# A two-layer decoder on one core: set-up and tail reordered, SiLU in one instruction, four program orders refitted

### What does this kernel compute?

```python
def silu(x): return x * sigmoid(x)
for x in batch:                                  # 4 rows of [256 tokens, 256]
    # layer 0
    q, k, v, u = split(x @ W_qkvu.T)             # 16 heads of 16
    q, k = silu(q), silu(k)
    o = sum over s <= t of (q_t . k_s) * exp(-slope_h * (t - s)) * v_s   # "linear attention"
    x = LN(x + (u * rms(o)) @ W_out.T)
    x = LN(x + softmax(LN(attention of x on the context)))
    x = LN(x + ffn(x))                           # down(silu(gate(x)) * up(x)), 688 wide, plus LoRA experts
    # layer 1
    xs, res = split(rms(x) @ W_in)               # mamba, 512 inner, 16 states
    u = silu(conv4(xs));  delta = softplus(...)
    y = scan(h = exp(delta*A)*h + delta*B*u; C*h) + u * D
    x = LN(x + (y * silu(res)) @ W_out)
    x = LN(x + softmax_attention(x, context))    # 32 query heads, 8 kv heads
    x = LN(x + moe_ffn(x))                       # 16 experts, 4 active, and a shared one
```

### What was edited?

Set-up: the constants go to another buffer and come with the slopes; x_t and the q and k columns of `w_l0` are loaded first, and the projections of q and k wait for these alone; the causal mask is put on the first 8 heads, the rest later; the identity copies and other tables move behind the linear attention. In the linear attention the ring of score buffers grows from 6 to 8 and the value products are issued one pair later. In the last back (row 3), part of the row maxima use the free F banks, five attention half groups are issued among `bm12` to `bm15`, and the four spinning matmuls at `bn0` are left out. In the feed-forward, the convolution and the gate, tanh on ScalarE and one or two VectorE instructions become one Silu on ScalarE. The four order tables are new. The scale factors of 0.5 that went with tanh are gone.

```diff
+BACK_LAST = (["bq1", "bq2", "bq3"] + BMAX[:9] + ["bn0"] + BMAX[9:12] +
+             ["bg0a", "bm12", "bg0b", "bm13", "bg1a", "bm14", "bg1b", "bm15", "bg2a", "bn1"] + BG[5:] +
+             BACK[BACK.index("ba1"):])
-AFTER = {"load": 2, "qkv": 1, "at0": 2, "at3": 1, "at5": 9, "oa": 8, "ob": 2, "xa": 1, "xb": 2, "xc": 2, "xd": 3,
-         "fa2": 2, "fa3": 1, "fg0": 1, "fg1": 1, "fg5": 5, "fd2": 3, "fd3": 2, "m2": 2, "m4": 1, "m5": 1, "d2": 1,
...
+AFTER = {"load": 2, "qkv": 4, "at2": 2, "at3": 2, "at5": 1, "at6": 3, "at7": 2, "oa": 2, "ob": 7, "xa": 1, "xb": 1,
+         "xc": 3, "xd": 4, "fa1": 1, "fa2": 1, "fa3": 2, "fg2": 1, "fg4": 1, "fg5": 1, "fd1": 3, "fd2": 3, "m1": 2,
+         "m2": 1, "m5": 1, "d2": 2, "d4": 2, "s2": 3, "s3": 1, "s4": 2, "s6": 2, "s7": 2, "s8": 2, "s10": 1, "s11": 2,
...
-IDLE_LAST = {"bq3": 11, "bn0": 4, "br1": 9}
+IDLE_LAST = {"bq3": 11, "br1": 9}
...
-        A_RING = 6
+        A_RING = 8
...
 def _(sp):
-            sp.dma_start(arena[:, 0:C_END], ins["consts"]).then_inc(consts_in, 16)
-            sp.dma_start(rows[:, :], ins["rows"]).then_inc(consts_in, 16)
-            sp.dma_start(vec[:, :], ins["vec"]).then_inc(consts_in, 16)
-            sp.dma_start(wk[:, :], ins["wk"]).then_inc(consts_in, 16)
+            sp.dma_start(cs, ins["consts"]).then_inc(consts_in, 16)
             def load(b):
-                sp.dma_start(w_l0, ins["w_l0"]).then_inc(l0_in, 16)
+                sp.dma_start(x_t[:, :, :], ins["x_t"][row]...).then_inc(xt_in, 16)
+                sp.dma_start(w_l0[:, 0:qk], ins["w_l0"][:, 0:qk]).then_inc(qk_in, 16)
+                sp.dma_start(w_l0[:, qk:], ins["w_l0"][:, qk:]).then_inc(l0_in, 16)
                 sp.dma_start(x_tok[:, :, :], ins["x_tok"][row]...).then_inc(x_in, 16)
-                sp.dma_start(x_t[:, :, :], ins["x_t"][row]...).then_inc(x_in, 16)
...
 def _(act):
-            act.wait_ge(consts_in, 64)
-            a.activation(a_neg[:, :], vec[:, V_ALOG:V_ALOG + DT * NS], ACT.Exp).then_inc(init_a, 1)
-            act.wait_ge(init_v, 4)
-            for h in range(H0):
+            act.wait_ge(consts_in, 16)
+            decays(0, EARLY_V)                       # 12 of the 16 heads, the rest at the end of "qkv"
...
                 if ph in FFN_G:
-                    a.activation(tf[0:r, m % 2, :], F[3 * (m % 2)][0:r, 0:S], ACT.Tanh, scale=0.5)\
+                    a.activation(tf[0:r, m % 2, :], F[3 * (m % 2)][0:r, 0:S], ACT.Silu)\
...
                 if ph in ("m4", "m5"):
-                    a.activation(th_u[:, half], acc[:, half], ACT.Tanh, scale=0.5).then_inc(af.step(f"th_u{i}"), 1)
+                    a.activation(u2[:, 2 * i:2 * i + 2, :]..., acc[:, half], ACT.Silu).then_inc(af.step(f"u2_{i}"), 1)
                 if ph == "m5":
-                        a.activation(th_c[:, 512 * i:512 * i + 512], F[3 - 3 * i][:, :], ACT.Tanh, scale=0.5)\
+                        a.activation(sres[:, 2 * i:2 * i + 2, :]..., F[3 - 3 * i][:, :], ACT.Silu)\
...
 def _(pe):
                 if ph == "qkv":
-                    pe.wait_ge(x_in, b * 48 + 48)
+                    pe.wait_ge(xt_in, b * 16 + 16)
+                    pe.wait_ge(qk_in, b * 16 + 16)
+                    project(F[1], wqk, (0, P), x_t, pf, "q")
+                    project(F[2], wqk, (D, D + P), x_t, pf, "k")
                     pe.wait_ge(l0_in, b * 16 + 16)
...
                 if ph in PAIRS:
-                    if i % 2 == 0 and i:
-                        q = i // 2
-                        linear_av(b, q - 1)
+                    if i % 2 == 1 and i >= 3:
+                        q = (i - 3) // 2
+                        linear_av(b, q)
...
 def _(dve):
-            v.tensor_tensor(decay[:, :, :], decay[:, :, :], causal mask of all 16 heads)
-            dve.wait_ge(init_v, N_INIT_V)
+            causal(0, EARLY_A)                       # 8 heads; heads 8 to 15 ahead of at1, at2 and at3
...
                 if ph == "oa":
+                        tables()                     # identity copies, pick, d_all, a_neg
...
                 if ph in FFN_G:
-                    v.scalar_tensor_tensor(ta[0:r, m % 2, :], tf[0:r, m % 2, :], 1.0, bank[0:r, 0:S], ALU.add,
-                                           ALU.mult).then_inc(df.step(), 1)
-                    own(df, b)
-                    v.scalar_tensor_tensor(hid0[0:r, m, :], ta[0:r, m % 2, :], 0.5, up, ALU.mult, ALU.mult)\
-                        .then_inc(df.step(f"hid{m}"), 1)
+                    v.tensor_tensor(hid0[0:r, m, :], tf[0:r, m % 2, :], up, ALU.mult).then_inc(df.step(f"hid{m}"), 1)
...
-                    conv_silu(b, 0)                  # (th_u + 1) * acc, 128 x 512, for u2_0; u2_1 in m5
-                        v.scalar_tensor_tensor(sres[...], th_c[...], 1.0, F[3 - 3 * i][:, :], ALU.add, ALU.mult)
```

More of the change, by code:

```diff
@@ new lines @@
+AFTER = {"load": 2, "qkv": 4, "at2": 2, "at3": 2, "at5": 1, "at6": 3, "at7": 2, "oa": 2, "ob": 7, "xa": 1, "xb": 1,
+         "xc": 3, "xd": 4, "fa1": 1, "fa2": 1, "fa3": 2, "fg2": 1, "fg4": 1, "fg5": 1, "fd1": 3, "fd2": 3, "m1": 2,
+         "m2": 1, "m5": 1, "d2": 2, "d4": 2, "s2": 3, "s3": 1, "s4": 2, "s6": 2, "s7": 2, "s8": 2, "s10": 1, "s11": 2,
+         "s13": 1}
+AFTER_POOL = {"load": 7, "qkv": 1, "at0": 3, "at1": 12, "at4": 10, "oa": 1, "fa1": 3, "fa3": 2, "fg1": 4, "fd2": 1,
+              "m1": 4, "m3": 3, "d2": 1, "s0": 2, "s2": 3, "s3": 1, "s4": 2, "s5": 1, "s6": 1, "s7": 2, "s8": 1, "s9":
+              1, "s10": 1, "s12": 1, "s13": 2, "u1": 1}
@@ L82 @@
+AFTER_PE = {"load": 2, "qkv": 1, "at2": 2, "at3": 1, "at4": 2, "at5": 2, "at6": 1, "at7": 7, "oa": 2, "ob": 5, "xa":
[3 rows of a table added]
+AFTER_DVE = {"load": 2, "at0": 1, "at2": 1, "at3": 2, "at4": 1, "at5": 3, "at6": 1, "at7": 7, "oa": 2, "xa": 1, "xb":
[3 rows of a table added]
 IDLE_FIRST = {"xa": 7, "fa1": 19}
-IDLE_LAST = {"bq3": 11, "bn0": 4, "br1": 9}
+IDLE_LAST = {"bq3": 11, "br1": 9}
 def merged(after):
@@ L95, with __init__, begin, mark @@
 class Steps:
[L100 to L110, removed]
+    def __init__(self, sem, known, credit):
+        self.sem, self.known, self.credit = sem, known, credit
+        self.number, self.count, self.batch = {}, credit, 0
+    def begin(self, b):
+        self.batch = b
     def step(self, name=None):
         self.count += 1
+        self.mark("end")
         if name is not None:
-            self.number[name] = self.count
+            self.mark(name)
         return self.sem
+    def mark(self, name):
+        self.number[name, self.batch] = self.count
     def at(self, name, b):
-        number = self.known["number"][name] if self.known else 1
-        return self.sem, b * self.total + (number + self.base)
+        if b < 0:
+            return self.sem, self.credit
+        return self.sem, self.known[name, b] if self.known else 1
     def last(self, b):
-        return self.sem, b * self.total + (self.count + self.base)
+        return self.sem, self.count
     def end(self, b):
-        return self.sem, b * self.total + (self.total + self.base)
+        return self.at("end", b)
 def build(nc, ins, out, known):
@@ L207, in build @@
         du = sb("du", [P, DT, S])
+        cs = du[:, :, :].rearrange("p d t -> p (d t)")[:, 0:C_END]
         bcp = sb("bcp", [P, S], BF16)
-        arena = sb("arena", [P, 8192 + 2048])
+        arena = sb("arena", [P, 8192 + 2560])
         kz = arena[:, 0:4096].rearrange("p (f v t) -> p f v t", f=KT, v=8)
-        A_RING = 6
+        A_RING = 8
         att = arena[:, 4096:4096 + A_RING * 384].rearrange("p (r n) -> p r n", r=A_RING)
[L215 to L220, removed]
+        qs = arena[:, 7168:7680]
+        ks = arena[:, 7680:8192]
+        us = arena[:, 8192:8704]
+        th_a = arena[:, 8704:9216]
+        th_b = arena[:, 9216:9728]
+        osq, uo = arena[:, 9728:10240], arena[:, 10240:10752]
         en = arena[:, 0:512].rearrange("p (t n) -> p t n", t=TT)
@@ L290, in build @@
         names = ["pe_front", "act_front", "dve_front", "pool_front", "pe_back", "act_back", "dve_back", "pool_back"]
-        steps = {n: Steps(sem(n), known.get(n), n.endswith("back")) for n in names}
+        steps = {n: Steps(sem(n), known.get(n), int(n.endswith("back"))) for n in names}
         pf, af, df, gf, pb, ab, db, gb = (steps[n] for n in names)
@@ L295, in build @@
         l0_in, f_in = sem("l0_in"), sem("f_in")
-        x_in = sem("x_in")
+        x_in, xt_in, qk_in = sem("x_in"), sem("xt_in"), sem("qk_in")
+        params_in = sem("params_in")
         c_in = sem("c_in")
@@ L303, in build @@
         init_a = sem("init_a")
-        N_INIT, N_INIT_V, N_INIT_A = 13, 6, 17
+        N_INIT, N_INIT_V, N_INIT_A = 13, 10, 17
+        EARLY_A, EARLY_V = 8, 12
+        LATE_CAUSAL = {2: (8, 10), 4: (10, 13), 6: (13, 16)}
         ORDER, ORDER_POOL = merged(AFTER), merged(AFTER_POOL)
@@ L308, in build, with run, go @@
         block = ctx.enter_context(nc.Block())
[L310 to L314, removed]
+        def run(front, back, front_steps, back_steps, order):
```

(119 more changed lines are left out.)

88 lines of the change are left out of this document (39 added, 49 removed), and 9 rows, old and new, of tables (AFTER_DVE, AFTER_PE).

### What did one profiled run look like?

The page is one execution under the profiler, slowest core; times in us unless marked ns, Lnnn a source line. Parts: engine busy times, 40 slices in busy tenths (PEclk is TensorE's granted clock), DMA queues, the critical chain, the costliest instruction groups (busy, mean ns, idle before and its releaser), DMA issues.

```text
span 1010.6 us, 13086 instructions
## 1 busy us (share of the span) xinstructions
PE 877.5 (87%) x4676; PEld 653.0 (65%) x4676; DVE 665.5 (66%) x1416; ACT 369.6 (37%) x818; POOL 354.7 (35%) x393
## 2 busy tenths in 40 slices
PE   4887675988999898888999898888999898779997
PEld 4665443753788687753787687753787686425886
DVE  5243599695455889895455889795456989753333
ACT  4111654316225544316225543316226533225111
POOL 3301396031032976131042875121042975000322
PEclk9898868899999999999999999999999999889999
DMA  6023100002012431202012531302022230300352
GB/s 211 18 89 121 49 1 0 1 1 108 1 48 78 170 94 32 104 2 107 1 61 65 170 94 32 105 1 107 1 69 73 78 110 17 104 1 2 113 153 89
DMA packets 21620, 67.69 MB, mean 67 GB/s; under 512 B 2796, under 2 KB 4716, under 8 KB 20404
## 3 DMA queue, kind: packets, MB, share of 16 engines
q1 hardware_dynamic: 21300, 66.80, 20.0%
q10 hardware_dynamic: 256, 0.07, 0.0%
HBM read 65.74 MB, written 1.05 MB: 66 GB/s over the span
## 4 chain that ended last, share of the span: by engine, by line
PE 46%; DVE 34%; issue 10%; ACT 7%; POOL 2%; ACTq 1%; DMA 0%; DVEq 0%; SPq 0%; POOLq 0%
PE B L764 24%; PE F L764 18%; DVE arena L1413 11%; DVE nmx L1490 5%; DVE arena L1425 3%; PE B L1053 2%; DVE q_t L1551 1%; ACT big L731 1%; DVE arena L1245 1%; ACT arena L562 1%; PE F L793 1%; DVE q_t L1556 1%; DVE arena L1458 1%; DVE x L1215 1%; POOL rs L439 1%
## 5 line engine op out<-in xcount | busy, mean ns | idle before, releaser
L764 PE MATMUL B<-spare,mw 128*128 128x256 f32 x880 | 207.9, 380 | 0.0
L764 PEld LDWEIGHTS B<-spare,mw 128*128 128x128 f32 x880 | 165.4, 190 | 22.6 <-issue 1.4
L1413 DVE TENSOR_TENSOR_SCAN arena<-F,arena 128x512 f32<-128x512 f32 x128 | 149.6, 1208 | 9.0 <-POOL arena L450 6.4
L687 ACT ACTIVATE F<-delta,a_neg 128x255 f32<-128x255 f32 x256 | 110.5, 468 | 113.8 <-DVE arena L1413 113.8
L542 POOL TENSOR_TENSOR spare<-q_t 128x256 f32<-128x256 f32 x112 | 80.5, 727 | 199.6 <-DVE q_t L1556 138.1
L457 POOL TENSOR_TENSOR arena<-du,arena 128x1024 f32<-128x1024 f32 x60 | 140.7, 2359 | 13.4 <-PE F L764 12.1
L764 PE MATMUL B<-mw,spare 128*128 128x256 f32 x448 | 114.4, 380 | 0.0
L764 PE MATMUL F<-arena,ident 128*128 128x256 f32 x400 | 110.2, 421 | 1.7 <-POOL arena L467 1.3
L764 PEld LDWEIGHTS B<-mw,spare 128*128 128x128 f32 x448 | 84.6, 190 | 13.0 <-issue 1.0
L764 PEld LDWEIGHTS F<-arena,ident 128*128 128x128 f32 x400 | 80.6, 214 | 16.0 <-POOL arena L467 2.4
L753 ACT ACTIVATE q_t<-B 128x256 f32<-128x256 f32 x112 | 41.6, 379 | 131.2 <-PE B L764 131.1
(11 more groups left out here) (224 smaller groups left out, 1308.4 us busy)
## 6 DMA issues: line engine op xcount, KB each, us to landing
mw<-in_w_moe SPq DMA_DIRECT2D x112, 384.0 KB, 3.1
room<-in_w_f SPq DMA_DIRECT2D x4, 2544.0 KB, 9.1
room<-in_w_l SPq DMA_DIRECT2D x4, 1280.0 KB, 6.0
w_m<-in_w_m SPq DMA_DIRECT2D x1, 2112.0 KB
x_tok<-in_x_tok SPq DMA_DIRECT2D x4, 256.0 KB, 6.2
x_t<-in_x_t SPq DMA_DIRECT2D x4, 256.0 KB, 6.3
y<-x SPq DMA_DIRECT2D x4, 256.0 KB, 2.2
w_lb<-in_w_lb SPq DMA_DIRECT2D x1, 504.0 KB
```

Source lines behind the costliest of these rows:

```text
L687: ins_ = a.activation(two(F[i])[:, s, 1:S], delta[:, d, 1:S], ACT.Exp, scale=a_neg[:, j:j + 1])
L764: return t_.matmul(dst, lhsT, rhs, start=start, stop=stop, skip_group_check=True)
L1413: v.tensor_tensor_scan(h, F[i][:, :], h, 0.0, ALU.mult, ALU.add)\
```

### How long did it take before?

| | before |
|---|---|
| median of 3 runs | 1017.26 us (1010.71 to 1017.77) |
| profiled execution, time and span | 1012.39 us, 1010.6 us |
| mean granted TensorE clock | 0.96 |
| busy: TensorE, VectorE, ScalarE, GpSimd | 87%, 66%, 37%, 35% |
| TensorE busy in 280 to 500 us, in 500 to 720 us | 201.55 and 200.65 us of 220 |
| TensorE busy in 130 to 180 us (front of row 0) | 32.61 us of 50, VectorE 48.61 |
| ScalarE busy in 500 to 720 us | 89.33 us of 220 |

### What did the forecast say?

Loads and constants bound the start, VectorE then ScalarE the last back, TensorE the interleaved stretches. Gains of 5 + 6.5 + 2.5 + 3 = 17 us, less about 1, gave 1001 us, between 990 and 1011.

### What happened to the run time?

Change in run time: -2.7%.

The changed kernel takes 985.11 us (984.03 to 988.93), against 1014.5 us before in the runs beside it: a ratio of 0.9734 on record, 95% interval 0.9696 to 0.9771 (the plain quotient of the two medians is 0.971). That is 29 us; 16 were forecast, counted from the 1017.26 us of the first three runs, and the time lies under the range of 990 to 1011. Some 3 us of the distance between 1001 and 985 is only that the kernel before has a lower median in these runs. The profiled execution took 984.03 us with a span of 982.2 us (1010.6 before), so the traces differ by 28.4 us.

What follows compares the result with a forecast made beforehand.

Steps and rivals of the forecast that it cites:

- the start: Start of the kernel: earlier loads and an 8-head mask bring scores 6 us earlier, put-off tables cost 1; net 5 us.
- the last back: Last back, row 3: idle time around the maxima removed and five half groups of Exps run earlier; 6 to 7 us gained.
- Silu in the front of row 0: Front of row 0, running alone: less VectorE work between gate and down product, against table loads; net 2 to 3 us.
- the third term: Three interleaved stretches: TensorE busy 201 of 220 us, so SiLU and new orders gain only 1 us each.
- the caution of the forecast: Interleaved stretches: SiLU can touch little, as TensorE is busy 201 of 220 us with the same work.
- the tables that were put off: Start: tables moved later were to cost about 1 us again at the output stage.
- Table loads: ScalarE: Silu needs its own table, four more loads per interleaved row and about one in row 0: 13, or 17 us.
- The rival: Interleaved stretches: table loads delay TensorE and new orders fit worse, 6 us lost in each, 1020 us; no separate chance given.

Runs made afterwards that it cites:

- the two mixtures of old and new tables: Changed kernel with TensorE's old order table alone put back: 1070.68 us; with TensorE's and VectorE's old tables put back: 1080.6 us.

### Why the time fell by more than forecast

The forecast added up 5 us for the start, 6.5 for the last back, 2.5 for Silu in the front of row 0 and 3 for the three interleaved stretches, less 1. An interleaved stretch is one front beside the back of the row before, here counted from ScalarE's tanh for q of one row to that of the next.

**The main cause is the four refitted order tables.** With the tanh form kept in both and nothing else different, the kernel with the new tables took 986.71 us and with the old ones 1001.8 us, 15 of the 29 us, and the whole interleaved stretches took 219.6 and 219.7 against 225.7 and 226.7 us. Taking Silu in addition shortens a stretch by 0.2 to 0.3 us. Why these four orders fit better than the old is shown only by the waits below.

**The step that failed** was the third term: "In the three interleaved stretches TensorE is busy 201 of 220 us and its work is the same, so SiLU and the new orders can touch little: I take 1 us each", 3 us in all. Measured: 7.4, 6.0 and 1.2 us, 14.6 in all; the third was 4.8 in the trace with only the last back put back, where the 10 us at the half clock that the changed kernel's trace has in it didn't fall. Two things were overlooked. The idle time of TensorE, 19 us a stretch, was open to the orders, and 4.6 of it went. And busy time isn't fixed work: at the half clock the same matmuls count for more. Before, 3 to 7 us of every stretch ran at it, and without them the busy time fell from 207.55 and 206.06 us to 204.86 and 204.77 us for the same 1145 matmuls (read where the trace has them all, in the kernel with only the last back put back). The places can be read from TensorE's waits in a whole stretch, before and then after (total us, times, longest):

```profile
PE F L764 <- DVE arena L1425: 5.1, 4, 2.3
PE F L764 <- ACT arena L562: 2.9, 3, 1.3
PE B L764 <- DVE nmx L1490: 2.5, 5, 0.6
...
PE F L764 <- DVE arena L1345: 0.7, 1, 0.7
```

```profile
PE F L779 <- DVE arena L1442: 2.5, 2, 1.3
PE F L779 <- ACT arena L572: 2.5, 3, 1.2
PE B L779 <- DVE nmx L1501: 2.1, 3, 0.8
PE B L779 <- ACT big L746: 2.1, 3, 1.3
```

The first line of each is TensorE waiting for VectorE's product of state and C in the mamba steps: 5.1 us before, 2.5 after. The scans' part of this stretch (row 2 to row 3) went from 77.4 to 73.7 us, and that from the output projection to the Softplus from 91.4 to 89.1. The feed-forward product (L1345), which Silu makes faster, had kept TensorE waiting for 0.7 us a stretch; for Silu the caution of the forecast was right.

**Start (to the output projection of row 0): 5 us forecast, 7.9 measured.** The mechanism of the earlier loads and the smaller mask, and the 6 us up to the scores, held (5.3 measured, 21.28 to 16.00 us). The forecast took 1 us off for the tables that were put off. They cost nothing: VectorE wrote them from 30.1 to 31.0 us, behind its last score product, and then stood idle for 2.75 us.

```profile
30.80 0.18 DVE L1214 TENSOR_SCALAR a_neg<-a_neg 128x64 f32<-128x64 f32 x1
33.73 0.69 DVE L1290 TENSOR_TENSOR arena<-F,arena 128x512 f32<-128x512 f32 x1 [2.75 <-ACT arena L604]
```

The time from the scores to the output projection fell by another 2.7 us, all of it in the linear attention, for which the forecast had no term; the 33.1 us from the tanh of q to that projection became about 29 in every trace with the new set-up. Whether the mask taken in parts, the longer score ring or the later value products give that wasn't separated.

**SiLU in the front of row 0: 2.5 us forecast, 2.4 between the traces before and after.** Where Silu alone differs it is more: 5.2 us with the new tables (151.1 against 145.9) and 6.2 with the old (151.0 against 144.8). The tanh form itself took 148.3 us before and 151.0 and 151.1 with the new set-up. The time at the half clock in this front differs too: 44 us before and after, 48 us in both tanh kernels with the new set-up, 37 us with Silu and the old tables. So 2.4 us is the value at equal half-clock time; how much of the rest is clock and how much Silu isn't separated.

**Table loads: thirteen more forecast, ten found.** The trace has 19 loads where it had 9, three more in each interleaved row, where four were forecast, and one in row 0. The Silu of the convolution is followed by Tanhs of the experts without a load, so one fewer in each interleaved row. Each is 1.28 us, and the Silu begins as it ends:

```profile
64.46 1.28 ACT L635 ACT_TABLE_LOAD   x1
65.76 0.38 ACT L635 ACTIVATE arena<-F 128x256 f32<-128x256 f32 x1
```

The Trainium skill, "ScalarE: Activation LUTs", section "What ACT_TABLE_LOAD costs", gives about 1283 ns for the load and about 1380 ns more for a drain. The trace agrees with the first number (1.28 us). Of the second nothing is seen here: 1.30 us after the load's start the Silu runs; by that page's sum ten loads would be an estimated 27 us of ScalarE. The engine is busy 94 of 219 us in a stretch, and with or without these loads a stretch is 219.4 or 219.6 us.

**Last back: 6 to 7 us forecast, 3.5 between these two traces, none between the medians.** From the first maxima to the last Exp the traces give 43.9 us before and 37.6 after: 6.3 us, as forecast. The mechanism is there: 10 of the 32 Exps, 5.5 us of them, ran before the last maximum was done. Against the changed kernel with the last back of before, the nearest pair, it is 4.7 us (42.3 against 37.6). Over the whole stretch from the last scan to the last store, the six traces with the new last back have 142.6 to 146.5 us, the two with the old one 149.6 and 150.0, so 3 to 7 us. The changed kernel has the longest of the six: around the maxima its granted clock was 0.66 over 25 us, before it was 0.80 (after, then before):

```profile
846.00:871.00 25.00, 18.76 (x85) 6.20 (x88) 20.22 (x36) 6.14 (x10) 0.00 (x0) 0.66 0.16 59
870.00:895.00 25.00, 17.41 (x78) 7.57 (x76) 19.34 (x34) 4.20 (x6) 0.00 (x0) 0.80 0.20 71
```

The changed kernel with the last back of before took 984.93 us against 985.11, but two of its four runs had a mean granted clock of 0.967 and 0.969, where every run of the changed kernel had 0.954 or 0.955; its two runs at 0.955 and 0.956 took 987.71 and 991.2 us. The forecast added up durations from the trace of before and had no term for more time at the half clock. What makes the clock fall there isn't shown. Just ahead of the maxima TensorE is busy 3.55 of 7.0 us after the change, and the clock falls in that window; before, it was busy even less, and the clock stayed up (after, then before):

```profile
847.00:854.00 7.00, 3.55 (x35) 2.85 (x36) 2.91 (x8) 3.31 (x4) 0.00 (x0) 0.74 0.43 170
872.00:879.00 7.00, 2.98 (x37) 2.13 (x37) 4.04 (x9) 3.20 (x4) 0.00 (x0) 1.00 0.41 160
```

**The rival** (table loads hold up TensorE and the new orders fit worse than the old, 6 us lost in each interleaved stretch, 1020 us) didn't come about with the tables as they are. That orders can fit worse is real, and larger than it had it: with TensorE's old table among three new ones a stretch took 248.2 and 249.3 us instead of 219.4, and the kernel 1070.68 us.

### What carries over to other kernels?

Where two streams are interleaved by hand, a bound engine's idle share (here 19 of 225 us, of which 4.6 went) is what an order can win, and its "busy" time has to be read beside the granted clock, and beside the number of records, before it is called fixed or changed. Orders of several engines belong together: here the two mixtures of old and new tables that were run took 1070.68 and 1080.6 us, both slower than all old or all new. Before two medians are compared, look at the mean granted clock of each run. When work is taken off an engine that isn't the one waited for, look up who waits for that work (here 0.7 us a stretch) before counting its durations.

### What did the runs show of the hardware?

The granted clock goes with the scatter. Two executions of the same instructions up to the last back differ by 4.8 us in the linear attention of row 3, one at 1.2 GHz for 10.3 us (a mean clock of 0.51 in that window), the other at 1.00 throughout. In the one that fell, TensorE had before it been waiting 0.5 to 0.8 us at a time between the maxima matmuls. Rows 1 and 2 of the same execution have the same waits and stayed at 2.4 GHz, so what tips it in one row and not in another stays open. The Trainium skill, "TensorE: Matmul & The Clock Gate", section "What's actually happening", has the gate set by how busy the engine was recently. The waits ahead of the fall agree with that; the same waits in the two rows that kept the clock show that they alone don't settle it.

One mismatched table out of four costs 86 us, 8.7% (1070.68 against 985.11), with the same 1145 matmuls in a stretch: the idle time of TensorE doubles, from 14.6 to 32.0 us, and its busy time rises by 12.5 us, from 204.8 us at full clock to 217.3 at a mean granted clock of 0.95.
